# A decoder layer's residual stream turned to columns, its scaled score rows made by ScalarE, on one core

## The edit

The stream is kept by columns through both attentions (`x1T`, `x2T`); the rows are made by transposing, for the second norm in the PSUM bank `abank` and for the third back into `xa`. The host also gives x transposed (`xT`), loaded group by group into three buffers, and Wq and Wk untransposed. The mean is taken out by a centring matrix (identity minus 1/128) folded into the keys, the Gram matrix, the router weights and one 128 x 128 query-key matrix `qk_s`, so the scores of the cross attention come straight from x1T and are scaled by the inverse deviation afterwards. ScalarE makes the rows scaled by the inverse norm of the scores (`normed`). It also adds the layer norm's result to the residual stream (`residual`), copies values and kept rows, and sums the exponentials while it makes them. The high and low parts of the scaled rows get two buffers. The pipelines are unrolled, without loops on registers.

TensorE loses `prep_transpose` (four transposes of the centred rows), `attn_transpose` (four of `h2`) and `attn_query` (the projection with Wq). `attn_keys` now multiplies the context by `qk_s`, and `attn_bias` is a new product of the context with `u_s`, the key-side bias term, into the same bank, after ScalarE has copied the first:

```diff
             def prep_gram(g):
+                wait(pe, s["kb_ready"], g - 2)
+                pe.wait_ge(xT_in[g % XB], 16 * (g // XB + 1))
                 for j in range(GT):
+                    mm = nc.tensor.matmul(gbank[:, j * P:(j + 1) * P], xT_s[:, g % XB, j * P:(j + 1) * P], gram[:],
+                                          start=True, stop=True)
                 mm.then_inc(s["qG_done"], 1)
...
-            steps = [[(attn_probs, -2)],
-                     [(attn_rows, -1), (attn_keys, -1), (prep_transpose, 1)],
-                     [(prep_gram, 1), (attn_out, -2)],
-                     [(attn_transpose, -1)],
-                     [(attn_query, -1), (prep_normed, 1)],
-                     [(attn_scores, -1), (attn_vals, -1)],
-                     [(router_transpose, -2)],
-                     [(router_logits, -2)]]
+            steps = [[(prep_gram, 1)],
+                     [(attn_probs, -2), (attn_rows, -1)],
+                     [(attn_keys, -1)],
+                     [(attn_out, -2)],
+                     [(prep_normed, 1), (attn_bias, -1)],
+                     [(router_rows, -2), (attn_scores, -1)],
+                     [(attn_vals, -1)],
+                     [(router_logits, -2)]]
...
             def bank_gram():
...
+                for c in range(2):
+                    mm = nc.tensor.matmul(sbank[c][:], centre[:], kT_s[:, c * W:(c + 1) * W], start=True, stop=True)
+                mm.then_inc(s["kc_centred"], 1)
+                pe.wait_ge(s["gram_a_ready"], 1)
+                nc.tensor.matmul(gbank[:, P:2 * P], gram_a[:], centre[:], start=True, stop=True).then_inc(s["gram_c"], 1)
+                pe.wait_ge(s["gram_b_ready"], 1)
+                nc.tensor.matmul(gbank[:, 2 * P:3 * P], centre[:], gram_b[:], start=True, stop=True).then_inc(s["gram_cc"], 1)
```

ScalarE:

```diff
+            def normed(g):
+                act.wait_ge(s["rn_ready"], g + 1)
+                for j in range(GT):
+                    t = nc.scalar.activation(hn[:, j, :], xa[:, g * GT + j, :], ACT.Copy, scale=rn[:, j:j + 1])
+                t.then_inc(s["hn_ready"], 1)
...
             def exps(g):
...
+                for j in range(GT):
+                    t = nc.scalar.activation(raw[:, j, :], negsc[:, j, :], ACT.Exp, scale=-1.0, bias=least[:, j:j + 1],
+                                             accum_out=den[:, j:j + 1])
...
+            def residual(g):
...
+                for t in range(g * GT, (g + 1) * GT):
+                    j = t - g * GT
+                    z = nc.scalar.activation(xa[:, t, :], xa[:, t, :], ACT.Identity, scale=z_scale[:, j:j + 1], bias=z_shift[:, j:j + 1])
...
-            steps = [[(copy_pT, -2)],
-                     [(keys, -1), (copy_qT, 1)],
-                     [(split_1, 0)],
-                     [(copy_h2T, -1)],
-                     [(query, -1)],
-                     [],
-                     [(split_2, 0)],
-                     [(copy_hnT, 1), (exps, -1)]]
+            steps = [[],
+                     [(copy_pT, -2)],
+                     [(keys, -1), (split_1, 0)],
+                     [(normed, 1)],
+                     [(residual, -3), (copy_hnT, 1)],
+                     [(key_bias, -1), (keep_x2, -2)],
+                     [(split_2, 0)],
+                     [(values, -1), (exps, -1)]]
```

VectorE and GpSimd:

```diff
-            order = [(add_bank, -1), (norms, 1), (norm2, -1), (normed, 1), (add_attn, -2), (norm3, -2), (shift, -1),
-                     (copy_h3T, -2), (values, -1), (keep_rows, -2), (copy_hnT, 1), (center, 2), (scale_logits, -2), (sums, -1)]
+            order = [(add_bank, -1), (norms, 1), (norm2, -1), (add_attn, -2), (copy_hnT, 1), (norm3, -2),
+                     (shift, -1), (rows3, -2), (copy_logits, -2), (sums, -1)]
...
+                if i == ROUTE:
                     choose_first(0)
-                    choose_second(0)
...
+                    if step is norm2 and i == ROUTE:
+                        choose_second(0)
+                    if step is copy_hnT and i == ROUTE:
                         copy_counts(0)
                         next_rows(0)
                         first_rows(0)
...
-                for n, (step, d) in enumerate(((scale2, -1), (scale1, 1), (scale3, -2), (scale3_rms, -2), (residual, -2))):
+                for n, (step, d) in enumerate(((scale1, 1), (scale2, -1), (scale3, -2))):
...
-            SENDS = ((0, 4, 1, 2, 8), (4, 0, 3, 3, 3))
+            SENDS = ((0, 4, 11), (4, 0, 9))
```

More of the change, by code:

```diff
@@ L24 @@
 JOINT = 15
-CONSTS = 16
-POOL3 = 3
+CONSTS = 14
+XB = 3
+CB = 2
+FILL_0 = 2
+FILL_1 = 5
 HALVES = 2
@@ L187, in decoder_kernel @@
         s = {n: sem(n) for n in names.split()}
+        xT_in = [sem(f"xT_in{u}") for u in range(XB)]
+        c_in = [sem(f"c_in{u}") for u in range(CB)]
         hrow_in = [sem(f"hrow_in{u}") for u in range(FU)]
@@ L194, in on @@
         def on(g):
-            return not isinstance(g, int) or 0 <= g < NG
+            return 0 <= g < NG
         def most(n):
-            return min(n, NG) if isinstance(n, int) else n
-        FIRST, LOOP0, LOOP1, LAST = -1, 3, NG - 2, NG
+            return min(n, NG)
+        FIRST, LAST = -1, NG
         ROUTE = HG + 2
[L204 to L215, removed]
         def splits(i):
-            if not isinstance(i, int):
-                return (i + 2,)
             return ((0,), (1, 2), (3, 4), (5,), (6,), (7,))[i] if 0 <= i < ROUTE else ()
-        def at(i, n):
-            return isinstance(i, int) and i == n
         TILES = HALVES * FT
@@ L263, in logit_columns @@
         def logit_columns(g):
-            late = isinstance(g, int) and g >= prev
-            return qbank[:, GT * SK:GT * (SK + E)] if late else gbank[:, 0:GT * E]
+            return qbank[:, GT * SK:GT * (SK + E)]
         def w2_part(e, part):
@@ L314, in fill @@
                     sp.dma_start(rows[u], spread(pad[:, u, :], 1, FT // FU)).then_inc(s["zfill"], 16)
-            def load_next(g):
+            for g in range(1, NG):
+                if g + 1 < NG:
+                    load_xT(g + 1)
                 for e in splits(g):
                     load_expert(e)
[L320 to L330, removed]
+                load_c(g)
+                if g == FILL_0:
+                    fill(0)
+                if g == FILL_1:
+                    fill(1)
             def results(h, groups):
@@ L440, in attn_rows @@
-                mm.then_inc(s["o_done"], 1)
+                    mm = nc.tensor.transpose(abank[:, j * P:(j + 1) * P], x1T[:, g % 2, j * P:(j + 1) * P], ident[:])
+                mm.then_inc(s["x1_rows"], 1)
             def attn_keys(g):
-                wait(pe, s["lg_copied"], g - 1)
[L444 to L448, removed]
@@ L467, in attn_scores @@
[L467 to L471, removed]
-                                          kTc[:, j * SK:(j + 1) * SK], start=True, stop=True)
+                wait(pe, s["nsq_ready"], most(g + 3))
+                wait(pe, s["kb_ready"], g)
+                if g == 0:
+                    pe.wait_ge(s["folded_ready"], 1)
@@ L482, in attn_out @@
                 for j in range(GT):
-                    mm = nc.tensor.matmul(vbank[:, j * P:(j + 1) * P], pT[:, j * P:(j + 1) * P], vc[:, j, :], start=True, stop=True)
+                    mm = nc.tensor.matmul(vbank[:, j * P:(j + 1) * P], vc[:, j, :], pT[:, j * P:(j + 1) * P], start=True, stop=True)
                 mm.then_inc(s["o2_done"], 1)
-            def router_transpose(g):
-                wait(pe, s["h2T_copied"], most(g + 2))
-                pe.wait_ge(s["h0_ready"], g + 1)
-                transposes(abank, h0).then_inc(s["h3T_done"], 1)
@@ L544, in iteration @@
                     bank_values(i, NC - 1)
-            pipeline(pe, iteration)
+            for i in range(FIRST, LAST):
+                iteration(i)
             number_reg = [pe.alloc_register(f"number{u}") for u in range(FU)]
@@ new lines, in key_bias, with values @@
+            def key_bias(g):
+                act.wait_ge(s["u_done"], g + 1)
+                wait(act, s["probs_ready"], g)
+                nc.scalar.copy(raw[:], gbank[:, 0:GT * SK].rearrange("p (j k) -> p j k", j=GT)).then_inc(s["kb_ready"], 1)
+            def values(g):
+                act.wait_ge(s["vc_done"], g + 1)
+                wait(act, s["o2_done"], g)
+                nc.scalar.copy(vc[:], tiles_of(vbank)[0:SK]).then_inc(s["vc_ready"], 1)
+            def exps(g):
+                act.wait_ge(s["least_ready"], g + 1)
+                wait(act, s["probs_ready"], g)
+                for j in range(GT):
+                    t = nc.scalar.activation(raw[:, j, :], negsc[:, j, :], ACT.Exp, scale=-1.0, bias=least[:, j:j + 1],
+                                             accum_out=den[:, j:j + 1])
+                t.then_inc(s["exp_done"], 1)
@@ L726, in iteration @@
                             step(i + d)
-            pipeline(act, iteration)
-            copy_oT(last)
+            for i in range(FIRST, LAST):
+                iteration(i)
```

(63 more changed lines are left out.)

458 lines of the change are left out of this document (205 added, 253 removed).

## The computation

```python
def bank(q, k, v):                       # q = layernorm(x)
    scores = q @ k.T                     # 1024 columns
    norm = linalg.norm(scores, axis=-1)
    return gelu(scores / norm * sqrt(1024)) @ v
def cross(query, ctx):                   # query = layernorm(x)
    q, k, v = query @ Wq.T + bq, ctx @ Wk.T + bk, ctx @ Wv.T + bv
    return softmax(q @ k.T) @ v
def ffn(h0):                             # h0 = layernorm(x)
    h = rms_weight * h0 * rsqrt(mean(h0 * h0) + 1e-6)
    top_w, top_i = top_k(softmax(h @ gate_w.T), 2); top_w /= top_w.sum()
    out = sum_k top_w[k] * (w2[top_i[k]] @ (silu(w1[top_i[k]] @ h) * (w3[top_i[k]] @ h)))
    return h0 + out
x = x + bank(layernorm(x)); x = x + cross(layernorm(x), ctx); x = x + ffn(layernorm(x))
```

## Where the time went without the edit

| | |
|---|---|
| median of 3 runs | 471.21 us (469.84 to 471.39) |
| profiled execution | 471.93 us, its span 470.0 us |
| TensorE busy | 397.3 us (85%) |
| VectorE busy | 318.7 us (68%) |
| ScalarE busy | 214.8 us (46%) |
| GpSimd busy | 241.3 us (51%) |
| mean granted TensorE clock | 0.931 of full speed |
| first and last copy of a bank result (`oT`) | start at 37.5 and 207.8 us |

### Profiler output for the unedited kernel

How to read it: one execution, slowest core, us unless ns; L and a number is a source line. 1 busy time by engine, 2 the same in 40 slices (tenths; PEclk the granted TensorE clock), 3 DMA queues, 4 the chain that set the end, 5 groups by cost and what they waited for, 6 DMA issues and landing times.

```text
span 470.0 us, 9451 instructions
## 1 busy us (share of the span) xinstructions
PE 397.3 (85%) x2370; PEld 320.0 (68%) x2371; DVE 318.7 (68%) x1002; ACT 214.8 (46%) x408; POOL 241.3 (51%) x279
## 2 busy tenths in 40 slices
PE   4679999779999869885888999999999999999800
PEld 4445567547676646563777899888899999999700
DVE  1437487617878866363679887777788888888645
ACT  2325575338373616241553455454455555555400
POOL 3133356161625167688142777677633378873432
PEclk9889999979999979896699999999999999999955
DMA  8510218902112901111011222222212341214153
GB/s 249 156 59 1 72 61 179 173 4 69 25 47 67 165 25 59 34 55 45 22 29 36 75 85 75 73 73 73 74 51 88 102 142 48 56 48 114 51 190 89
DMA packets 42814, 36.89 MB, mean 78 GB/s; under 512 B 4987, under 2 KB 37704, under 8 KB 42792
## 3 DMA queue, kind: packets, MB, share of 16 engines
q1 hardware_dynamic: 38248, 27.28, 23.9%
q0 software_dynamic: 4544, 9.35, 6.0%
HBM read 20.02 MB, written 16.59 MB: 78 GB/s over the span
## 4 chain that ended last, share of the span: by engine, by line
PE 35%; POOL 13%; DVE 10%; issue 6%; DMA 3%; ACT 0%; DVEq 0%; POOLq 0%; ACTq 0%; SPq 0%
PE s L394 16%; POOL hrows L1236 9%; PE gb L591 6%; PE gb L593 3%; POOL yrows L1276 3%; DVE xa L1103 2%; PE tb L588 2%; PE vb L588 2%; PE ab L588 2%; PE o_acc L564 1%; DMA hrows<-hk,pos 1%; DMA yrows<-ysb,target 1%; POOL rstd L1143 1%; DVE ysb L1064 1%; DMA hk<-yrows 1%
## 5 line engine op out<-in xcount | busy, mean ns | idle before, releaser
L1276 POOL DMA_INDIRECT yrows<-ysb,target x78 | 75.3, 965 | 72.1 <-DVE ysb L1064 63.4
L591 PE MATMUL gb<-w,turned_hi 112*128 x312 | 98.7, 366 | 1.4 <-DVE ysb L1064 1.4
L1236 POOL DMA_INDIRECT hrows<-hk,pos x64 | 62.3, 974 | 22.1 <-issue 21.2
L645 ACT ACTIVATE shared<-s 128x512 f32<-128x512 f32 x64 | 38.2, 598 | 76.2 <-PE s L394 76.0
L394 PE MATMUL s<-w_hi,hT_hi 128*128 x156 | 68.4, 439 | 2.4 <-DVE hT_lo L1052 1.6
L593 PE MATMUL gb<-w,turned_lo 112*128 x312 | 69.9, 224 | 0.0
L412 PE MATMUL o_acc<-shared,vN_s 128*128 128x512 f32 x128 | 68.6, 628 | 0.1
L591 PEld LDWEIGHTS gb<-w,turned_hi 112*128 112x128 f32 x312 | 61.1, 196 | 6.6 <-issue 1.7
L593 PEld LDWEIGHTS gb<-w,turned_lo 112*128 112x128 f32 x312 | 60.0, 192 | 0.0
L394 PE MATMUL s<-w_hi,hT_lo 128*128 x156 | 57.4, 368 | 0.0
L394 PE MATMUL s<-w_lo,hT_hi 128*128 x156 | 57.3, 368 | 0.0
(11 more groups left out here) (164 smaller groups left out, 856.3 us busy)
## 6 DMA issues: line engine op xcount, KB each, us to landing
hrows<-silu SPq DMA_DIRECT2D x6, 838.5 KB, 13.0
hrow<-hrows SPq DMA_DIRECT2D x78, 64.5 KB
hk<-yrows SPq DMA_DIRECT2D x8, 512.0 KB, 4.1
w_raw<-w13T SPq DMA_DIRECT2D x8, 448.0 KB, 3.7
out<-xa SPq DMA_DIRECT2D x8, 256.0 KB, 2.3
w_raw<-w2T SPq DMA_DIRECT2D x8, 224.0 KB, 4.2
yrows<-ysb,target POOLq DMA_INDIRECT x78, 2.3
cT<-ctxT SPq DMA_DIRECT2D x8, 154.0 KB, 2.3
```

Source lines behind the costliest of these rows:

```text
L591: nc.tensor.matmul(gbank[:, 0:2 * P], aT_hi[:, u, c, :], w2_2[:, bass.ds(at_c, 2 * P)], start=(c == 0), stop=False)
L645: nc.scalar.activation(gated[:, c % 2, :], sbank[c % 2][:], ACT.Gelu).then_inc(s["gelu_done"], 1)
L1236: G.indirect_dma_start(hrows[h], bass.IndirectOffsetOnAxis(pos[k][:, t:t + 1], 0), hk_rows[:, t, :], None).then_inc(scattered[h][k], 16)
L1276: G.indirect_dma_start(yrows[m // FT], bass.IndirectOffsetOnAxis(target[:, m:m + 1], 0), ysb[:, m % FU, :], None).then_inc(y_free[m % FU], 16)
```

## Timing with the edit

New time over old: 1.0217, so slower.

| | before | changed |
|---|---|---|
| median (range) | 471.24 us (469.84 to 471.39) | 481.35 us (479.37 to 482.47) |
| ratio, changed to before | | 1.0217, 95% interval 1.0177 to 1.0256 |
| profiled execution, its span | 471.93, 470.0 us | 479.37, 477.6 us |
| TensorE, VectorE, ScalarE, GpSimd busy | 397, 319, 215, 241 us | 391, 268, 234, 220 us |
| mean granted clock of TensorE | 0.931 | 0.910 |

The kernel is 10.1 us slower, though three of four engines have less to do. The profiled execution of the changed kernel was the shortest of its four; its span shows 7.6 us of the growth.

A forecast was written before the change was run, and what follows sets the result against it. TensorE was taken to hold the pipeline mostly, GpSimd's 32 scatters its end. The first scatter 3 to 6 us sooner and about 5 us saved behind it were summed to 8 to 9 us less: 463 us, range 451 to 474.

The forecast's parts named there:

- The pipeline's pace, 1.3 to 2 us a group sooner from fewer transposes and no query product: TensorE, each pipeline group: modelled durations save 2.9 us net of the key bias product; 1.3 to 2 us counted for overlap.
- six groups of it carry 8 to 12 us to the routing: Pipeline ahead of the routing: TensorE's gain per group, over six groups, was to give 8 to 12 us.
- 3 to 6 and 8 to 9: The prediction's sums: first scatter 3 to 6 us forward from 168.7 us; whole kernel 8 to 9 us less.
- Five us for the longer start: Kernel start: two more Gram products and copies and centring the keys delay the first scaled rows 5 us.
- Four us back because ScalarE makes the scaled rows: Scaled rows move from VectorE to ScalarE: of TensorE's 6.2 us wait for them, 4 expected back.
- Three us off for late Gelus on a fuller ScalarE: ScalarE in the pipeline: some 4 us more work a group makes Gelus late, costing 3 us in all.
- The rival by which ScalarE's queue delays every group (477 us): In-order ScalarE delays a Gelu and scaled rows, 2 us each per group, plus longer start: 477 us; slower given 0.16.
- Two us for the choice standing behind more steps at the routing: At the routing: the choice stands behind more of the pipeline's steps, costing 2 us.
- Five us saved among the scatters: Behind the first scatter: GpSimd loses two chains of four RMS steps and small additions, about 5 us.
- From the first expert tile on the change hardly touches anything: From about 225 us on, TensorE is busy on expert tiles that the change hardly touches.
- h2 and its transposes leave the last stretch and that the scatters hide that: Last stretch before the expert tiles: h2 and its transposes go, but the scatters hide that gain.

## Afterwards

### Why the prediction was wrong

463 us was forecast (451 to 474, faster at 0.74); the kernel took 481.35 us against 471.24, a ratio of 1.0217 (1.0177 to 1.0256).

**The main cause** is a block of three transfers in SyncE's DMA queue, which fill the row table of half 0 (838 KB each). The change puts the loads of xT, the columns of x, into the same queue, and TensorE needs xT of group 4 at the head of an iteration. In the changed kernel it stood 13.1 us for it at 77.9 to 90.9 us; before the change ScalarE stood there 8.4 us for weights and TensorE 6.1 us behind it. By the marks the stop costs 7.0 us more than it did, and that is the change's share of it. With the three transfers issued one each behind the loads of three groups, and nothing else altered, the changed kernel took 464.61 us, 0.9831 of the kernel before (0.9788 to 0.9873). That edit also takes away what the old kernel lost at this place. It is the main cause because the kernel without it is faster than the old one, and no other edit alone gave that; in what the change added it is about as large as the second.

**The second cause**, 8.0 us in the trace, lies at the hand-over to the expert tiles, in two parts. Up to the result of tile 0 it took 3.6 us more, because the third norm's statistics stand behind the first expert rows on VectorE, ahead of the division for which TensorE waits 3.5 us. With the third norm moved ahead of those rows this part was back at 15.2 us (15.4 before the change) and the kernel took 477.35 us. From the result of tile 0 to that of tile 3 it took 4.5 us more (17.7 against 13.2), and no run took that away: it was 17.4 to 18.0 us in all nine. VectorE has 2.9 us more to do there, TensorE waits 5.6 us for it where it waited 2.7, and the clock falls again; what sets it stays open. With the last group's attention steps ahead of the first rows on all engines, the first tiles had less to do, which made up for it: from the first product of tile 0 to the result of tile 5 it took 35.7 us (43.2 in the changed kernel, 35.2 before) and the kernel 474.1 us.

With both edits the kernel took 458.16 us, 13.7 us less than the kernel before (471.9). How much of that is the redesign's is not shown, since the old kernel lost 7.5 us at the fills as well and the same edits were not made to it.

Point by point:

- *The pipeline's pace, 1.3 to 2 us a group sooner from fewer transposes and no query product.* Right where nothing else held TensorE: 20.1 us for group 4 instead of 22.1. The step that failed is the next one, that six groups of it carry 8 to 12 us to the routing. It took it that a group ahead of time stays ahead. The gain of the first three groups ran into the fills: group 2 was 1.9 us early, group 3 was 3.2 us late. The sum had no term for any transfer, and what the runs showed in its place is the stop of 13.1 us behind the fills. (The terms as given add up to 2 to 6 us at the first scatter and 7 to 11 in all, where 3 to 6 and 8 to 9 were written; that is small beside the miss.)
- *Five us for the longer start.* It was 3.4: the first product of the bank scores began at 20.27 instead of 16.90 us.
- *Four us back because ScalarE makes the scaled rows.* TensorE's wait for them did fall, from 6.2 to 0.6 us, but ScalarE hardly earned it. With VectorE making the rows again in the new order the wait was 2.0 us and the kernel took 480.75 us, not to be told from 481.35: VectorE's row took 345 ns there, not 724. The price was read off the old order, where four rows took 3.7 us beside GpSimd's weight splits and 0.87 without, and that order went with the change.
- *Three us off for late Gelus on a fuller ScalarE.* None seen: TensorE was busy 20.00 of 20 us in two windows from 100 to 140 us. The rival by which ScalarE's queue delays every group (477 us) named the right side by the wrong mechanism.
- *Two us for the choice standing behind more steps at the routing.* Too small: the first scatter came 16.2 us after group 5's bank result, against 13.9, and that bank result was itself held 1.9 us by the first choice on VectorE. Together that is about 4 us.
- *Five us saved among the scatters.* Nearly: the first scatter to the first load of expert rows took 49.0 us, against 53.0. That made up for the late first scatter, and the expert tiles began at 224.3 us, 1.1 us before their old time. The forecast had them 8 to 9 us early.
- *From the first expert tile on the change hardly touches anything.* This is the other step that failed, by 8.0 us. The forecast said that h2 and its transposes leave the last stretch and that the scatters hide that; it didn't ask what now stood behind the first expert rows. The statistics of the third norm were part of `add_attn` and ran ahead of the first rows; after the change they are part of `norm3`, behind them, and the probabilities must now be divided by VectorE before TensorE can transpose them, where the old kernel scaled the result. Moving only the third norm and the kept rows ahead cut the time from the first product of tile 0 to the result of tile 5 from 43.2 to 39.65 us; taking the last group's probabilities and output out of the tiles as well cut it to 35.7.

The clock is a companion here rather than a cause that was shown. It stood at 0.50 (1.2 GHz) at the first product of tile 0 in every kernel but one, and TensorE had been idle 10.8 us before it in the changed kernel. It came back 6 us later in the kernel before and 13 us later in the changed one; with the third norm moved it came back after 9 us, and tile 0 was as quick as before the change. Between tiles 0 and 3 it fell again in the changed kernel, and the products took 1.6 us more than before (12.71 against 11.08 us), which is an estimate of its share of the 4.5 us. With 50 products added in that idle time the first product of tile 0 ran at the full clock, and the clock was at 0.50 again within the tile; up to the result of tile 5 it took 40.1 us, against 39.65 with the same order and no added products. What a full clock through those tiles would give was not reached by any run.

The size of the main cause is less sure than its name. The changed kernel's profiled execution was its shortest (479.37 us) and that of the kernel with spread fills its longest (469.13), so the two traces show 10.2 us where the medians differ by 16.7. The marks that the traces give (group 3's bank result 10.9 us sooner, the first expert product 9.3 us sooner) account for what the traces show. A second pair of kernels that differ only in the fills, both with the last group's attention early, is closer to the medians: 474.1 against 458.16 us, 15.9 apart, and 14.7 apart in their traces, with group 3's bank result 13.5 us sooner and the first scatter 15.1.

### What to carry to other kernels

When a change makes a pipeline faster, list the transfers that share a queue with its loads, and ask which engine needs the first load behind a large one, and when: moving one load ahead of the fills only handed the wait to the next (a wait of 13.1 us for xT became one of 11.4 through ScalarE), while cutting the block into three pieces took it to 2.1 us. At a hand-over between phases, read each engine's fixed order for steps whose inputs are long there but which stand behind the first wait of the next phase; work moved into the idle time before that wait was worth 7.3 us. When such a move brings a stretch back to its old length, compare its parts as well: here tile 0 became 4.0 us shorter than it had been (11.4 against 15.4), and tiles 1 to 3 stayed 4.5 us longer. Take the price of an operation from the order in which it will run: a scaled row on VectorE took 724 ns in the old order and 345 in the new one.

### What the runs showed that was not expected

- Spreading the fills alone gave 16.7 us, moving the last group's attention alone 7.3, and the two together 23.2, although the second fills idle time (10.8 us before the first expert rows) that might have gone with the first.
- With 36 products added in TensorE's idle time before the first expert rows, the last of them ended at 220.7 us; the granted clock was still 1.00 from 222 to 223 us and 0.50 from 224 us. With 50 of them it fell within the first expert tile, though the first product there had run at the full clock. The Trainium skill ("TensorE: Matmul & The Clock Gate", section "What's actually happening") says that the gate goes by how busy TensorE has been recently; the trace agrees, with a clock that outlived the last product and then fell.
- Of the ten executions of the kernel with only the third norm moved, four took 471.7 to 474.2 us and six 477.3 to 478.7. None of the short ones was profiled, and what sets them apart stays open.
